# Second-layer attention exponents sent to all partitions by DMA through DRAM instead of by TensorE transposes

**Profile.** One profiled execution on the slowest core, in us unless ns is written; L12 is line 12 of the kernel. 1 busy time (PEld: TensorE's weight loads), 2 busy tenths in 40 slices (PEclk: granted clock), 3 DMA queues, 4 the chain that ended last, 5 costly groups with the idle time before them and its releaser, 6 DMA issues. The chain is left out here.

```text
span 1693.9 us, 22718 instructions
## 1 busy us (share of the span) xinstructions
PE 1664.3 (98%) x8109; PEld 1415.0 (84%) x8109; DVE 1207.4 (71%) x2346; ACT 785.7 (46%) x1247; POOL 154.2 (9%) x126
## 2 busy tenths in 40 slices
PE   7899999999999999999999999999999999999998
PEld 6688888888877888888888888888888888988898
DVE  8844456554698887888778688878876758786447
ACT  5234332222455654565456546545655535554340
POOL 0022222222210000000000000000000001032003
PEclk9999999999999999999999999999999999999999
DMA  4155557865554765476566557645744546123122
GB/s 172 45 185 188 192 187 180 223 226 184 199 198 149 218 150 130 181 196 168 165 187 166 188 145 217 161 128 183 196 132 155 199 187 150 28 97 103 57 84 103
DMA packets 134755, 271.11 MB, mean 160 GB/s; under 512 B 24170, under 2 KB 83188, under 8 KB 122100
## 3 DMA queue, kind: packets, MB, share of 16 engines
q1 hardware_dynamic: 133492, 266.51, 51.2%
q0 software_dynamic: 1152, 3.15, 1.0%
HBM read 209.22 MB, written 60.40 MB: 159 GB/s over the span
## 5 line engine op out<-in xcount | busy, mean ns | idle before, releaser
L41 PE MATMUL psum<-ph,hc 128*128 128x512 f32 x768 | 299.8, 390 | 2.2 <-DVE pl L983 1.2
L42 PE MATMUL psum<-pl,hc 128*128 128x512 f32 x768 | 299.0, 389 | 0.0
L43 PE MATMUL psum<-ph,hc 128*128 128x512 f32 x768 | 298.9, 389 | 0.0
L922 DVE CUSTOM_DVE_ANT_0 junk<-psum,a_bc 128x512 bf16<-128x512 f32 (+1 forms) x256 | 130.0, 555 | 183.6 <-ACT st L598 168.5
L41 PE MATMUL psum<-w2h,hh 128*128 128x512 f32 (+1 forms) x768 | 260.1, 339 | 0.3 <-DVE hl L1074 0.3
L42 PE MATMUL psum<-w2l,hh 128*128 128x512 f32 (+1 forms) x768 | 259.9, 338 | 0.0
L43 PE MATMUL psum<-w2h,hl 128*128 128x512 f32 (+1 forms) x768 | 258.7, 337 | 0.0
L41 PE MATMUL psum<-wh,xTh 128*128 128x512 f32 x570 | 222.8, 391 | 0.0
L43 PE MATMUL psum<-wh,xTl 128*128 128x512 f32 x570 | 221.9, 389 | 0.0
L42 PE MATMUL psum<-wl,xTh 128*128 128x512 f32 x570 | 221.9, 389 | 0.0
L598 ACT CAST st<-psum 128x512 fp32r<-128x512 f32 x96 | 56.4, 587 | 275.7 <-PE psum L43 258.4
(11 more groups left out here) (274 smaller groups left out, 2828.1 us busy)
## 6 DMA issues: line engine op xcount, KB each, us to landing
hc<-h_scratch SPq DMA_DIRECT2D x96, 1024.0 KB, 5.3
h_scratch<-st SPq DMA_DIRECT2D x96, 512.0 KB, 3.2
w2r<-in_L_gnn_W SPq DMA_DIRECT2D x96, 384.0 KB, 6.8
wr<-in_L_gnn_W SPq DMA_DIRECT2D x12, 1536.0 KB, 8.4
gwr<-in_L_gnn_W SPq DMA_DIRECT2D x24, 384.0 KB, 3.4
row_bc<-logits_scratch SPq DMA_DIRECT2D x16, 512.0 KB, 12.6
expo_bc<-expo_scratch SPq DMA_DIRECT2D x16, 512.0 KB, 6.3
xr<-in_x SPq DMA_DIRECT2D x2, 1536.0 KB, 8.3
```

Source lines behind the costliest of these rows:

```text
L41: nc.tensor.matmul(out, sh, mh, start=first, stop=False, skip_group_check=not grouped)
L42: nc.tensor.matmul(out, sh, ml, start=False, stop=False, skip_group_check=not grouped)
L43: return nc.tensor.matmul(out, sl, mh, start=False, stop=last, skip_group_check=not grouped)
L922: nc.vector.tensor_tensor_reduce(out=junk[:, s % 2, 0:hi - lo], in0=banks[n % 6][:, lo:hi], in1=a_bc[q % 2][:, k, lo:hi], scale=1.0, scala ...
```

**Old kernel.**

- time, median of 3: 1694.48 us (1694.4 to 1695.66)
- the profiled execution: 1695.66 us
- its span: 1693.9 us
- PE busy: 1664.3 us (98%)
- DVE busy: 1207.4 us (71%)
- ACT busy: 785.7 us (46%)
- POOL busy: 154.2 us (9%)
- granted TensorE clock: 1.00

**Task.**

```python
def gat_layer(x, W, a_s, a_d, b, edge_index, concat):
    h = (x @ W).reshape(n, H, C)
    alpha_s = jnp.einsum('nhc,hc->nh', h, a_s)
    alpha_d = jnp.einsum('nhc,hc->nh', h, a_d)
    e = jax.nn.leaky_relu(alpha_s[src] + alpha_d[dst], NEG_SLOPE)
    m = jax.ops.segment_max(e, dst, num_segments=n)
    e = jnp.exp(e - m[dst])
    denom = jax.ops.segment_sum(e, dst, num_segments=n)
    alpha = e / (denom[dst] + EPS)
    msg = h[src] * alpha[:, :, None]
    out = jax.ops.segment_sum(msg, dst, num_segments=n)
    ...
# GAT, elu, GAT; x = layernorm(x + that); then two gcn_conv; x = layernorm(x + that)
```

**Modification.** The exponents of the second half of the second layer are saved to a new DRAM scratch by a DMA of single elements, and brought back with a broadcast to `expo_row` in all partitions, both issued by SP ahead of the load of the second half of x. The eight transposes, the two copies and their semaphore waits go; TensorE's wait for the first half's exponentials, which read banks 6 and 7, stands ahead of the last column block. In the first layer the broadcast for head 0 is issued directly behind its save, instead of five blocks later; the load of the next logits row and all that SP issues later now come behind the wait for that save.

```diff
+        expo2_d = nc.dram_tensor("expo2_scratch", [2 * HNB, P], F32, kind="Internal").ap()
...
                     if (q, b) == (5, 6):
                         save_exponents(0)
+                        spread_exponents(0)
                         load_row(1)
-                    if (q, b) == (6, 3):
-                        spread_exponents(0)
                     if (q, b) == (6, 6):
                         save_exponents(1)
...
             load_x(0)
+            sp.wait_ge(expo2_step, 12)
+            sp.dma_start(expo2_d.rearrange("k p -> p k"), expo2[:, 1, :, :].rearrange("p k c -> p (k c)"), allow_slow_non_contiguous=True).then_inc(expo_saved, 16)
+            sp.wait_ge(expo_saved, 16 * (U + 1))
             sp.wait_ge(ex_done, U * FB)
+            sp.dma_start(expo_row[:, :, :].rearrange("p k n -> p (k n)"), expo2_d.rearrange("k p -> (k p)").partition_broadcast(P)).then_inc(expo_in, 16)
             load_x(1)
             sp.wait_ge(logit2_sum, 4 * HNB)
...
                         if half == 1 and i == 0:
-                            for k in range(2):
-                                act.wait_ge(expo2_full, 3 + k)
-                                nc.scalar.copy(expo_row[:, k, :], banks[7 - k][:, :]).then_inc(row_out, 1)
-                            act.wait_ge(row_out, 3)
+                            act.wait_ge(expo_in, 16 * (U + 1))
                         exponentials2(half, i)
...
                     if s == NB - 1:
                         last.then_inc(agg_full, 1)
-                if s == NB - 3:
-                    pe.wait_ge(e_done, LATER + NB)
-                    for k in range(2):
-                        pe.wait_ge(expo2_step, 11 + k)
-                        for c in range(HNB):
-                            last = spread(banks[7 - k], c, expo2[:, 1, k, c:c + 1])
-                        last.then_inc(expo2_full, 1)
-            pe.wait_ge(row_out, 3)
+            pe.wait_ge(e_done, LATER + NB)
             for s in range(NB):
                 last = add_source(0, s, HNB - 1)
             last.then_inc(agg_full, 1)
```

More of the change, by code:

```diff
@@ L131, in graph_and_layers @@
     x, gat_w1, gat_w2 = t["x"], t["gat_w1"], t["gat_w2"]
-    logits2_d, x1_d = t["logits2_d"], t["x1_d"]
+    logits2_d, expo2_d, x1_d = t["logits2_d"], t["expo2_d"], t["x1_d"]
     x1, sxh, sxl, ch = t["x1"], t["sxh"], t["sxl"], t["ch"]
```

**Outcome.** Change in run time: +0.62%.

| | before | after |
|---|---|---|
| time, median | 1694.45 us (1694.4 to 1695.66) | 1705.49 us (1704.5 to 1706.01) |
| the profiled execution | 1695.66 us | 1709.86 us |
| its span | 1693.9 us | 1708.1 us |
| PE busy | 1664.3 us | 1669.3 us |
| granted TensorE clock | 1.00 | 0.997 |

The change makes the kernel slower: ratio 1.0062, 95% interval 1.0045 to 1.0081, that is 10.5 us by the ratio and 11.0 us by the medians. The profiled execution of after was 4.4 us longer than the median of the others, so its trace is read for places and causes, and the sizes are taken from the timed runs.

A forecast was written before the change was run, and what follows sets the result against it. The prediction took TensorE to be full where the second layer turns to its second half, with VectorE having to hand it weights in time. Sum: 1694.5 + 5.5 = 1700.0 us, first layer counted as nothing; range 1697.0 to 1704.5.

The forecast's parts named there:

- one loss of 5.5 us in the second layer: Turn to the second half of targets: the late row makes VectorE 7.8 us late, a gap takes some back, 5.5 are left.
- the first layer was put at nothing: First layer, around 282 us: the earlier broadcast stops the queue and delays saves of st, but nothing is counted for it.
- the ring of four and six PSUM banks: First layer: these buffers should cover the late saves of st behind the stopped queue, so no loss is counted.
- The stop: First layer: the earlier broadcast stops the queue for some 10 us around 282.
- The second-layer step: Second layer, turn to the second half: save and broadcast bring the row at about 1457.2, not 1448.66; 5.5 us are lost.
- a row 16.0 us behind the complete exponents: Second layer: exponents complete at 1441.18, then save 10.5, broadcast 5.2 and issues 0.3; row there at about 1457.2.
- one chain of VectorE and ScalarE: Second layer: the eighth p2l block and the normalisations behind it run in it, so they and the end shift by 5.5 us.
- VectorE's idle gap of 2.30 us: Second layer, ahead of the bank reading at 1462.79: it takes back some of the 7.8 us, leaving 5.5.
- Its sum for two transfers that land at their best: Second layer, strongest way to the other side: row at 1455.2, about 3 us remain, time 1697.5 us.

**Why the prediction was wrong.**

Forecast were 1700.0 us, range 1697.0 to 1704.5, from one loss of 5.5 us in the second layer. Measured were 1705.49 us, 11.0 us slower than before by the medians (10.5 by the ratio). The direction was right; the time lies above the range, because the change has two losses of about the same size and the prediction counted one.

The main cause of the measured outcome: a save of single floats to DRAM, whose landing SP waits for, was put into a path in two places. In the second layer it makes a row of exponents late, and that part of the change alone took 4.8 us (ratio 1.0028, 1.0016 to 1.0041). In the first layer the wait for it stops SP's queue and a broadcast then goes ahead of the saves that were held up; that part alone took 4.4 us (ratio 1.0026, 1.0015 to 1.0036). The whole change has ratio 1.0062 (1.0045 to 1.0081).

- **The step that failed: the first layer was put at nothing.** The change issues one broadcast there earlier, behind a wait of SP for a save, and the prediction said that saves of `st` "come later, but the ring of four and six PSUM banks should cover that, so I count nothing". The stop was foreseen with its right length (some 10 us; it was 11.4, from 282.9 to 294.3 in the trace), but the reserve was counted for one consumer only, TensorE's results. ScalarE waits for the free `st` buffer in the same in-order stream in which it makes `wh` for the next group, 8.96 and 4.21 us in the changed kernel. GpSimd needs those copies for `wl`, and TensorE needs all six `wl` at the start of the group: in the kernel before, the last one ended at 312.59, and TensorE began the group at 313.32. That reserve is 0.7 us, not a ring of four blocks.
- **Neither half of that part makes the loss alone.** With SP waiting for the save but the broadcast left in its old place the kernel took 0.7 us more than before, and with the broadcast early but no wait for the save 0.5 us more, both within the error; together it was 4.4 us. The last `wl` of the group came 1.1, 1.5 and 3.4 us later in the three traces (less what each was late before), against a reserve of 0.7, and TensorE waited 0.24, 0.69 and 2.52 us. That the two cost more together than their sum is not shown: each alone has a second wait one group later (0.70 and 1.20 us), the traces had lost 1.6 and 2.5 us by then against 4.4, and the intervals of the two times reach up to 2.4 and 2.0 us. The broadcast of 512 KB ahead of the held-up saves moved ScalarE's next copy from 299.13 to 302.28, in a run that was 0.7 us ahead of the other up to there.
- **The wait is paid nearly twice over.** With this part alone TensorE waited 2.52 us and the granted clock was then 0.64 and 0.50 for the next two stretches of 2 us; 1.8 us more went there. The prediction had no term for the clock after a wait. In the words of the Trainium skill, page "TensorE: Matmul & The Clock Gate", section "Part 1: The HAM clock gate", the gate is set "based on how busy the PE has been recently"; this trace agrees, with 1.00 before the wait and 0.50, the 1.2 GHz level, at 318 to 320 us.
- **The second-layer step was right, and its terms close.** In the second layer the change replaces transposes by a save and a broadcast. Forecast was a row 16.0 us behind the complete exponents; with this part alone it was 15.4 (save 10.8, broadcast 4.6), in the whole change 17.1 (11.6 and 5.5). Forecast were 5.5 us of loss, carried by one chain of VectorE and ScalarE; alone it measured 4.8 (interval 2.7 to 7.0), and the eighth `p2l` of that trace ended 4.6 us late, less what the trace was late before. VectorE's idle gap of 2.30 us ahead of its fourth bank reading was used up, as forecast: in the changed kernel that wait is gone. TensorE's clock fell in that trace too, to 0.50 from 1468 to 1470 us behind a wait of 3.77 us, but TensorE was not what held up the next stage: it still waited 0.9 us for VectorE's `sxl` at its start, as in the kernel before, and that start was 4.6 us late, like the eighth `p2l`.
- **Why a row that is 8 us late costs 4.8.** VectorE works in order and three bank readings (4.3 us) stand behind the first weights of the second half, so a late row holds up the second weights as well. Of the 8 us, idle gaps of 0.77 and 2.30 us ahead of the first and the fourth bank reading take some back. With the readings put ahead of those weights, they run while the row is on its way, and the loss shrinks from 4.8 us to 0.7 us (ratio 1.0004, 0.9994 to 1.0014), with the row no earlier.
- **The save, not the broadcast, is the price.** With the save left out and other data broadcast at once, the row was used 4.8 us behind the exponents (before: 7.5), and the kernel took 1696.12 us against 1696.92 before, which is no measurable difference (ratio 0.9995, 0.9985 to 1.0004). What the 1.03 us of transposes that TensorE no longer makes are worth, with nothing against them, stays inside that error.
- **The range was too tight on top.** Its upper end stood 4.5 us above the sum and had no term for a second loss, at a place that had been dismissed by an argument without a row. Its sum for two transfers that land at their best was short as well: a row at 1455.2 us leaves 3.5 us by the prediction's own steps, not about 3, and so 1698.0 us, not 1697.5.

**What to carry to other kernels.**

Before a wait goes into the stream of the engine that issues the DMAs, list what it issues behind that wait, and follow each to all who depend on it: the reserve is the smallest one along all those paths, here 0.7 us of `wl`, not the four buffers of the ring that is held up. Two delays that each nearly fit into a reserve can draw on the same one, so they are to be added before they are compared with it. And a DMA round trip can replace on-chip transposes only where its latency (here 15 to 17 us against 7.5) has other work of the in-order engines ahead of it; moving that work up can be worth more than the transfer's own time.

**What the runs showed of the hardware.**

- 4 KB as 1024 single floats from SBUF to DRAM took 10.8 us (with the second-layer part of the change alone) and 11.6 us (with the whole change) from its issue until SP could go on, with almost nothing else to move. A broadcast of 512 KB behind it landed in 4.6 and 5.4 us. Neither traffic nor the packets themselves fill the time of the save. With the second-layer part alone it was issued at 1441.73; this is that trace for the 2 us behind it and the 8 us behind those (length, busy time of PE, granted clock, DMA share, GB/s), with the page's line of packets for the first stretch:

```profile
1442.00:1444.00 2.00, 2.00 (x13) 1.00 0.23 2
1444.00:1452.00 8.00, 8.00 (x47) 1.00 0.00 0
...
DMA packets 1040, 0.00 MB, mean 2 GB/s; under 512 B 1040, under 2 KB 1040, under 8 KB 1040
```

All 1040 packets lie in the first 2 us, and for 8 us behind them the trace has none; what the save waits for there is not shown. The Trainium skill, page "DMA: Bandwidth & Descriptors", section "Why small descriptors are slow (HBM only)", names a fixed overhead for each packet and each descriptor. The profile page agrees in the count, with 25226 packets under 512 B with the save and 24186 in the same kernel without it, but the trace does not put the time of the save there.
- TensorE needs no long wait to lose its clock: after 2.52 us idle the granted clock was 0.50 in a stretch of 2 us, after 3.77 us 0.50, after 5.51 us 0.53, and after waits of 0.24 and 0.69 us it stayed at 1.00.
- At 1.9 us the wait alone does not decide it. All eight kernels have a wait of 1.87 to 1.91 us that ends between 532 and 539 us. In six of them, the kernel before among these, the clock stayed at 1.00 behind it. With the whole change, and with the first layer's broadcast issued early but without SP's wait for the save, it fell to 0.50 (at 540 to 542 and at 538 to 540 us), and later work came 1.0 us later by it. What makes the difference is not settled.
